# Reordering the opening of a decoder layer kernel: loads, zeroing, centring and a few products of zeros

**Profiler page.** One profiled execution on the slowest core, in us unless ns is written; L12 is line 12 of the kernel. 1 busy time (PEld: TensorE's weight loads), 2 busy tenths in 40 slices (PEclk: granted clock), 3 DMA queues, 4 the chain that ended last, 5 costly groups with the idle time before them and its releaser, 6 DMA issues.

```text
span 350.9 us, 7922 instructions
## 1 busy us (share of the span) xinstructions
PE 325.7 (93%) x2798; PEld 280.3 (80%) x2798; DVE 243.7 (69%) x499; ACT 247.0 (70%) x627; POOL 186.7 (53%) x174
## 2 busy tenths in 40 slices
PE   0888999999999999999999999999987699998996
PEld 0676878899888999888998888999876477786885
DVE  5999976767657675665856757675769968867644
ACT  1567798897797888789788887877754376638340
POOL 5856884675475477457547666455491853223000
PEclk9999999999999999999999999999999899999699
DMA  7680120002012012001201200740000000000002
GB/s 236 166 216 3 31 88 5 18 19 83 0 30 90 0 30 69 20 0 30 90 0 30 92 2 1 103 50 1 2 0 2 2 1 2 2 3 0 31 2 90
DMA packets 22055, 14.38 MB, mean 41 GB/s; under 512 B 10632, under 2 KB 22032, under 8 KB 22032
## 3 DMA queue, kind: packets, MB, share of 16 engines
q1 hardware_dynamic: 22032, 14.08, 15.4%
HBM read 11.98 MB, written 1.05 MB: 37 GB/s over the span
## 4 chain that ended last, share of the span: by engine, by line
PE 74%; DVE 15%; ACT 5%; issue 3%; DMA 1%; POOL 1%; SPq 0%; ACTq 0%; DVEq 0%; POOLq 0%
PE banks L838 20%; PE banks L898 12%; PE banks L884 11%; PE banks L869 8%; PE banks L850 5%; PE banks L859 3%; PE banks L1110 3%; PE banks L1033 2%; PE banks L1076 2%; DVE xn L1193 2%; PE banks L1017 2%; PE banks L1049 2%; DVE fhm_lo L1462 2%; DVE sin_t L1255 2%; PE banks L1000 1%
## 5 line engine op out<-in xcount | busy, mean ns | idle before, releaser
L491 POOL TENSOR_TENSOR qk<-cos_t,sin_t 128x512 f32<-128x512 f32 x64 | 82.4, 1287 | 82.5 <-DVE sin_t L1255 82.5
L1253 DVE TENSOR_TENSOR cos_t<-banks,cst 128x512 f32<-128x512 f32 x64 | 43.9, 686 | 34.5 <-ACT swapped L653 34.4
L660 ACT ACTIVATE expd<-masked,nmax 128x64 f32<-128x64 f32 x128 | 43.1, 338 | 12.3 <-DVE nmax L1265 11.9
L652 ACT ACTIVATE swapped<-banks 64x512 f32<-64x512 f32 x64 | 38.1, 595 | 15.6 <-PE banks L838 14.6
L1255 DVE TENSOR_TENSOR sin_t<-swapped,cst 128x512 f32<-128x512 f32 x64 | 47.6, 743 | 0.0
L1283 DVE TENSOR_TENSOR ao_lo<-banks,ao_hi 128x512 fp32r<-128x512 f32 x32 | 22.1, 690 | 27.8 <-ACT ao_hi L682 27.8
L838 PE MATMUL banks<-xT_hi,wqk_hi 128*128 128x512 f32 x112 | 38.2, 423 | 0.9 <-ACT xT_hi L630 0.7
L653 ACT ACTIVATE swapped<-banks 64x512 f32<-64x512 f32 x64 | 37.8, 590 | 0.8
L869 PE MATMUL banks<-probsT,vals 128*128 128x128 f32 x256 | 34.1, 276 | 2.7 <-ACT probsT L670 2.2
L838 PE MATMUL banks<-xT_lo,wqk_hi 128*128 128x512 f32 x112 | 35.5, 399 | 0.0
L838 PE MATMUL banks<-xT_hi,wqk_lo 128*128 128x512 f32 x112 | 35.0, 394 | 0.0
(11 more groups left out here) (174 smaller groups left out, 785.2 us busy)
## 6 DMA issues: line engine op xcount, KB each, us to landing
w_st<-in_L_attn_w_qkv SPq DMA_DIRECT2D x24, 256.0 KB, 3.2
wo_st<-in_L_attn_w_out SPq DMA_DIRECT2D x8, 256.0 KB, 2.7
xr<-in_x SPq DMA_DIRECT2D x4, 256.0 KB, 3.5
kblk<-kT SPq DMA_DIRECT2D x16, 64.0 KB, 3.3
out<-xn SPq DMA_DIRECT2D x8, 128.0 KB, 1.7
cx<-in_ctx SPq DMA_DIRECT2D x3, 256.0 KB, 6.9
xn<-in_L_ffn_A SPq DMA_DIRECT2D x1, 512.0 KB, 3.9
xn<-in_L_ffn_B SPq DMA_DIRECT2D x2, 256.0 KB, 5.0
```

The lines of the kernel that those rows point to most:

```text
L491: pool.tensor_tensor(qk[h][i][:, :], cos_t[i][:, :], sin_t[i][:, :], ALU.add).then_inc(qk_roped[i], 1)
L652: act.activation(swapped[i][0:S, :], bk[S:P, :], ACT.Copy)
L660: i = act.activation(expd[h][:, t, :], masked[h][:, t, :], ACT.Exp, bias=nmax[h][:, t:t + 1], scale=1.0, accum_out=rsum[h][:, t:t + 1])
L1253: dve.tensor_tensor(cos_t[i][:, :].rearrange("p (b n) -> p b n", n=S), bk[:, :].rearrange("p (b n) -> p b n", n=S), cos.unsqueeze(1).to_br ...
```

**Starting point.**

| what | value |
|---|---|
| median of three runs | 353.11 us |
| profiled execution | 352.72 us, span 350.9 us |
| TensorE busy | 325.7 us (93%) |
| ScalarE busy | 247.0 us (70%) |
| VectorE busy | 243.7 us (69%) |
| GpSimd busy | 186.7 us (53%) |
| chain that ended last | TensorE 74%, VectorE 15%, ScalarE 5%, issue 3% |

**Task.**

```
x = x + attn(layernorm(x), w_qkv, w_out)         # 16 heads of 128, rotary, causal
x = x + xattn(layernorm(x), ctx, ...)            # 16 query heads, 4 key heads of 16, context 64 wide
x = x + ffn(layernorm(x), A, B, Wr, br)          # 8 experts of rank 64, the best one chosen per token

def layernorm(x):
    m, v = mean(x), var(x)
    return (x - m) / sqrt(v + 1e-5)
```

**Change tried.** The weights of queries and keys are loaded ahead of tokens 4 to 7 (token tiles, as everywhere here), and the loads of the context's rows and of `wo` come last. VectorE centres tiles 0 to 3 and makes their low parts before it takes the statistics of tiles 4 to 7, and it centres those between the rotation of the first queries and that of the first keys. GpSimd zeroes `probsT` and `vblk` at the very start; it splits the first weights only once tiles 0 to 3 are centred. ScalarE takes the weights of the values, and places the context's values, later. TensorE multiplies zeros four times (128x128 by 128x512, float32) as soon as `probsT` is zero.

```diff
@@ -238,6 +238,7 @@
         vblk_zeroed = sem("vblk_zeroed")
         probsT_zeroed = sem("probsT_zeroed")
         ctx_loaded = sem("ctx_loaded")
+        ctx_rows_loaded = sem("ctx_rows_loaded")
         kblk_loaded = sem("kblk_loaded")
         out_stored = sem("out_stored")
         dve_step = sem("dve_step")
@@ -393,23 +394,23 @@
             load_x(0)
             load_x(1)
             sp.dma_start(ident, consts[:, 0:P]).then_inc(ident_loaded, 16)
+            load_w(0, 0)
+            load_w(0, 1)
             load_x(2)
             load_x(3)
-            load_w(0, 0)
-            load_w(0, 1)
             sp.dma_start(cst[:, P:CONST_N], consts[:, P:CONST_N]).then_inc(consts_loaded, 16)
             load_w(0, 2)
-            load_wo(0)
+            small, rows = small_loaded, rows_loaded
+            sp.dma_start(wr_st[:, :], ffn_wr).then_inc(small, 16)
+
+            sp.dma_start(wst2[:, 0:2, :], wx_o.rearrange("(k p) c -> p k c", p=P)).then_inc(small, 16)
             sp.dma_start(cx[:, :, :], ctx_v).then_inc(ctx_loaded, 16)
-            for half in range(2):
-                sp.dma_start(cx2[half * S:(half + 1) * S, :, :], ctx_in.rearrange("b s d -> s b d")).then_inc(ctx_loaded, 16)
-            small, rows = small_loaded, rows_loaded
             sp.dma_start(kw_bc[:, :], k_norm_w.rearrange("(a n) -> a n", a=1).to_broadcast([P, XC])).then_inc(rows, 16)
             sp.dma_start(qw_bc[:, :], q_norm_w.rearrange("(a n) -> a n", a=1).to_broadcast([P, D])).then_inc(rows, 16)
             sp.dma_start(br_bc[:, :], ffn_br.rearrange("(a n) -> a n", a=1).to_broadcast([P, E])).then_inc(rows, 16)
-            sp.dma_start(wr_st[:, :], ffn_wr).then_inc(small, 16)
-
-            sp.dma_start(wst2[:, 0:2, :], wx_o.rearrange("(k p) c -> p k c", p=P)).then_inc(small, 16)
+            for half in range(2):
+                sp.dma_start(cx2[half * S:(half + 1) * S, :, :], ctx_in.rearrange("b s d -> s b d")).then_inc(ctx_rows_loaded, 16)
+            load_wo(0)
 
             sp.wait_ge(xT_ps_done, TILES // 2)
             sp.dma_start(xn[:, 0:4, :], ffn_a.rearrange("e r d -> (e r) d").rearrange("(m p) d -> p m d", p=P)).then_inc(ab_loaded, 16)
@@ -441,15 +442,15 @@
 
         @block.gpsimd
         def _(pool):
+            pool.memset(probsT[:, :, :, :], 0.0).then_inc(probsT_zeroed, 1)
             pool.memset(mhalf[:, :], -0.5).then_inc(pool_step, 1)
-            pool.memset(kblk[:, 0, 0:12, :, :], 0.0).then_inc(kblk_zeroed, 1)
+            pool.memset(vblk[:, :, :, :], 0.0).then_inc(vblk_zeroed, 1)
+            pool.memset(kblk[:, 0, 0:10, :, :], 0.0).then_inc(kblk_zeroed, 1)
             pool.wait_ge(pool_step, 1)
 
-            for c in range(CHUNKS):
+            def token_rstd(c):
                 pool.wait_ge(var_done, c + 1)
                 pool.tensor_tensor(rstd[:, c * CT:(c + 1) * CT], veps[:, c * CT:(c + 1) * CT], mhalf[:, 0:CT], ALU.pow).then_inc(rstd_done, 1)
-                if c == 0:
-                    pool.memset(kblk[:, 0, 12:B, :, :], 0.0).then_inc(kblk_zeroed, 1)
 
             def lo_qk(h, it):
                 hi, lo = wqk[home(it)]
@@ -468,9 +469,11 @@
                 pool.wait_ge(wo_hi_done, it + 1)
                 pool.tensor_tensor(lo[:, :, :], wo_st[:, :, :], hi[:, :, :].bitcast(F32), ALU.subtract).then_inc(wo_lo_done, 1)
 
+            token_rstd(0)
+            pool.wait_ge(xn_done, CT)
             lo_qk(0, 0)
-            pool.memset(probsT[:, :, :, :], 0.0).then_inc(probsT_zeroed, 1)
-            pool.memset(vblk[:, :, :, :], 0.0).then_inc(vblk_zeroed, 1)
+            pool.memset(kblk[:, 0, 10:B, :, :], 0.0).then_inc(kblk_zeroed, 1)
+            token_rstd(1)
 
             def prepare_cross(u):
 
@@ -637,7 +640,7 @@
 
                 act.wait_ge(vblk_zeroed, 1)
                 act.wait_ge(probsT_zeroed, 1)
-                act.wait_ge(ctx_loaded, 48)
+                act.wait_ge(ctx_rows_loaded, 32)
                 for half in range(2):
                     rows = slice(half * S, (half + 1) * S)
                     act.activation(vblk[rows, :, :, half * XV:half * XV + XD],
@@ -697,14 +700,17 @@
                 for u in range(4):
                     if u == 0:
                         hi_qk(1, it)
-                        hi_v(it)
+                        if mode != "first":
+                            hi_v(it)
                     if u == 3:
                         hi_o(it)
                         hi_qk(0, it + 1)
                     unit(it * 4 + u, it * 2 + u // 2, u, mode)
                     if mode == "first" and u == 0:
+                        hi_v(it)
                         tokens_high(2)
                         tokens_high(3)
+                    if mode == "first" and u == 1:
                         place_values()
 
             iteration(0, "first")
@@ -811,7 +817,10 @@
 
         @block.tensor
         def _(pe):
-            pe.wait_ge(ident_loaded, 16)
+            def warm_up():
+                pe.wait_ge(probsT_zeroed, 1)
+                for _ in range(4):
+                    pe.matmul(BW0[:, :], probsT[:, 0, :, :], probsT[:, :, :, :], start=True, stop=True)
 
             def transpose_tokens(d):
                 for t in range(2):
@@ -820,6 +829,8 @@
                         i = pe.transpose(bank[XT_BANKS[d]][:, (2 * k + t) * P:(2 * k + t + 1) * P], xn[:, 2 * d + t, k * P:(k + 1) * P], ident)
                 i.then_inc(xT_ps_done, 1)
 
+            warm_up()
+            pe.wait_ge(ident_loaded, 16)
             transpose_tokens(0)
             transpose_tokens(1)
 
@@ -1205,21 +1216,23 @@
 
             token_stats(0)
             token_var(0)
-            token_stats(1)
             centre_tokens(0)
-            token_var(1)
             tokens_low(0)
             tokens_low(1)
-            centre_tokens(1)
+            token_stats(1)
+            token_var(1)
             dve.wait_ge(consts_loaded, 16)
-            dve.tensor_copy(identb[:, :], ident)
-            dve.tensor_copy(xmaskb[:, :], C("xmask")).then_inc(cons_done, 1)
+
+            def mask_constants():
+                dve.wait_ge(ident_loaded, 16)
+                dve.tensor_copy(identb[:, :], ident)
+                dve.tensor_copy(xmaskb[:, :], C("xmask")).then_inc(cons_done, 1)
 
             def prepare_keys(u):
 
                 k3, k4 = "p t (g d) -> p (t g) d", "p t (g f d) -> p (t g) f d"
                 if u == 0:
-                    dve.wait_ge(ctx_loaded, 48)
+                    dve.wait_ge(ctx_loaded, 16)
                     step(dve.tensor_tensor(ks[:, :, :], cx[:, :, :], cx[:, :, :], ALU.mult))
                     step(dve.tensor_reduce(cssq[:, :], ks[:, :, :], AX_X, ALU.add))
                     dve.tensor_scalar(cssq[:, :], cssq[:, :], 1.0 / XC, EPS, ALU.mult, ALU.add).then_inc(cssq_done, 1)
@@ -1291,6 +1304,8 @@
                 for u in range(4):
                     n, s = it * 4 + u, it * 2 + u // 2
                     rope(n, 0)
+                    if mode == "first" and u == 0:
+                        centre_tokens(1)
                     if mode == "first" and u > 0:
                         copy_prepared((1, 3, 4)[u - 1])
                     if has(mode, u, 1):
@@ -1308,6 +1323,8 @@
                         ao_low(n - 2, ((u - 2) % 4) // 2, u % 2)
                     if mode == "first" and u % 2:
                         copy_prepared((2, 5)[u // 2])
+                    if mode == "first" and u == 0:
+                        mask_constants()
                     if mode == "first" and u < 3:
                         prepare_keys(u)
                     if mode == "first" and u == 3:
```

**Outcome.** Slower: a run takes 0.98% more time than it did.

The changed kernel took 355.86 us (median of 6 runs, 354.62 to 356.7) beside 352.5 us for the kernel before: a ratio of 1.0098, 95% interval 1.0061 to 1.0135. The forecast was 351.0 us, with a range from 347.8 to 353.6 us. The profiled execution of the changed kernel took 356.11 us.

A forecast was written before the change was run, and what follows sets the result against it. VectorE was taken to bound the kernel where the change acts, TensorE the loop behind it. The gains, said not to add, became one lead at the second unit's rotation: 353.1 - 2.1 = 351.0 us, range 347.8 to 353.6 us.

The forecast's parts named there:

- the second unit's rotation: On VectorE, ahead of the loop: claimed to come at 22 us instead of 23.94 us.
- nothing behind it takes this back: Behind that rotation: the loop was claimed to inherit VectorE's whole lead, as TensorE is 93% busy.
- fast first projection: TensorE, first unit: zeros bring the fast clock forward; twelve products save 2.4 us, first queries and keys about 3.5 us earlier.
- second centring: VectorE, tiles 4 to 7: 4.2 us instead of 5.78 us, as part of GpSimd's zeroing has moved ahead.
- way to a slower end: TensorE idles about 5 us after the first projection, its clock falls, the second projection costs 2.4 us more: 354.5 us.
- first centring: VectorE, tiles 0 to 3: no longer behind the statistics of tiles 4 to 7, a gain of 1.0 us.

**Why the prediction was wrong.**

**The main cause: the context's values are placed at a moment when TensorE waits for ScalarE.** The forecast had no term for this piece. It takes 2.2 us of ScalarE wherever it stands. Before the change it lay ahead of the swaps of the second unit, where VectorE was behind anyway: those swaps ended at 21.8 us, and VectorE took them up at 23.94 us. Moved behind the second unit, it delays the swaps of the third unit and the copy of the transposed probabilities behind them. TensorE's wait for these grew from 0.9 to 1.9 us, and in the stretch that followed its granted clock was 0.60, so that two products of the third projection took 1.05 us instead of 0.63 us. With this piece alone put back the changed kernel took 352.77 us instead of 355.86 us, and its ratio to the kernel before fell from 1.0098 to 1.0007. With this piece alone added, the kernel before became slower by a ratio of 1.0068 (0.37 to 0.98%).

**The step that failed** is the claim that VectorE would reach the second unit's rotation about 2 us earlier and that "nothing behind it takes this back", for the reason that TensorE is 93% busy. VectorE came 0.76 us earlier there, and the second iteration on TensorE started 2.7 us later (44.59 us, 41.90 us before). The forecast did not look at what each moved operation would stand in front of on its own engine, and so put the move of the values at nothing.

**The missing gain: the products of zeros bring a lead that the clock takes back.** The forecast of a fast first projection held: two products in 0.62 us instead of 1.05 us. Its twelve products took 3.39 us instead of 5.05 us, 1.7 us saved where 2.4 us had been counted, as the last of them had run fast before as well. The forecast took the saving to be lasting. But tiles 4 to 7 arrive when VectorE and GpSimd have them ready, from about 16 us, so the early end only lengthens TensorE's idle stretch to 3.52 us, and the transposes and the start of the second projection then ran at a granted clock of 0.62. Without the zeros the second projection ran at the fast level and the first scores came 1.63 us earlier than with them. With the values put back, the kernel took 352.77 us with the zeros and 352.04 us without (ratios 1.0007 and 0.9953); with four more products of zeros in the gap, so that the clock did not fall, 351.02 us (0.9941). Leaving out the zeros also moved a piece of GpSimd's work out from beside the second centring (1.38 us instead of 3.27 us); filling the gap left the centring as it was, so there the clock's share stands alone: the first scores came at 21.98 us instead of 23.78 us. No run shows the zeros to earn anything: with the gap filled the kernel is level, within the intervals, with the one that has none. The forecast had named this fall as its way to a slower end, and left it out of its sum.

The Trainium skill, "TensorE: Matmul & The Clock Gate", Part 1, says that TensorE's clock has two levels, 1.2 and 2.4 GHz, and that the slow one is the default which activity releases. The traces agree: two products of 512 columns took 1.05 or about 0.62 us, apart from stretches that hold a change of level.

**The sum, from three runs:** the change without the zeros and without the late values -0.47% (ratio 0.9953), the zeros +0.54% (0.9953 to 1.0007), the late values +0.91% (1.0007 to 1.0098), together +0.98%. These are differences of ratios whose intervals are 0.3 to 0.4% to either side, so the order of the last two is less sure than that each of them costs time. Taken in the other order each costs about as much: without the zeros the late values take the ratio from 0.9953 to 1.0031, and the zeros then take it to 1.0098.

**What held:** the first centring came 1.0 us earlier, and the second one took less time, 3.26 us where 5.78 us was measured before and 4.2 us was forecast. The size was off in where this leads: the second unit's rotation was put at 22 us and came at 23.18 us. VectorE worked up to 23.08 us without a wait, so its own work set this time; TensorE's slow projection, whose swap ended at 23.15 us, added no more than 0.1 us. The forecast's sum also takes off 2.1 us where 23.94 - 22 is 1.94 us.

**What stays open:** in the profiled executions the changed kernel is 2.7 us behind at the second iteration, 1.6 us at the late product, one of the last projections of queries and keys, and 2.4 us at the end. The loop gives some of it back: from 45 to 100 us TensorE was busy for all 55.0 us after the change and for 54.3 us before. The part behind the late product adds 0.8 us again; the granted clock falls in stretches there too (0.75 from 330 to 340 us, 0.86 before), and no run here tells what sets where. Nor does a run take the reordered loads, the zeroing, the later weights of the values and the new order of centring apart; together, without the zeros and with the values put back, they gained 0.5%.

**What to carry to other kernels.**

When a piece of filler work is moved on an engine, read from the trace what stands right behind its new place and who waits for that, even if the engine is only 70% busy. The products that made TensorE's clock rise early cost time here, because a gap followed them: where the next inputs are set by other engines, an earlier end becomes a longer idle stretch, and here the clock fell just ahead of the next products. A forecast of a reordering has to carry its lead through each later meeting of two engines until the loop starts.

**What was not expected of the hardware.**

Behind a wait of 1.91 us TensorE's granted clock read 0.60; behind one of 0.86 us in the same place, with the values put back, two products took 0.63 us. From 11 to 15 us of the kernel before the granted clock reads 1.00, although two products took 1.05 us in most of that stretch, so durations have to be read beside it:

```profile
10.97:15.00 4.03, 4.03 (x10) 3.12 (x11) 4.03 (x3) 2.04 (x4) 4.03 (x4) 1.00 0.61 120
```

Centring four tiles on VectorE took 1.38 us beside an idle GpSimd and 5.78 us beside a busy one. In the kernel with the values back and without the zeros, GpSimd waited 2.41 us for ScalarE just then, and the second centring took 1.38 us as well; its VectorE and then its GpSimd timeline:

```profile
15.61 1.38 DVE L1197 TENSOR_SCALAR xn<-xr,bn,rstd 128x256 f32<-128x256 f32 x4
```

```profile
13.79 1.28 POOL L460 TENSOR_TENSOR wqk_lo<-w_st,wqk_hi 128x512 fp32r<-128x512 f32 x1
17.48 1.86 POOL L465 TENSOR_TENSOR wv_lo<-w_st,wv_hi 128x512 fp32r<-128x512 f32 x1 [2.41 <-ACT wv_hi L621]
```

The Trainium skill, "GPSIMD Engine Reference", section "8. Key points", says that GpSimd shares its interfaces to SBUF with VectorE and contends with some kinds of VectorE instructions. The trace agrees that the two contend: the same four operations took four times as long with GpSimd at work. That the centring is of those kinds no run here shows.
